# Gathering the source rows of a four-layer graph network partly during the degree counting

## The chip, the cores and the metric

The kernel runs on one core of a Trainium2 chip. The core has five engines with a queue of instructions each: TensorE (PE, matmul), VectorE (DVE), ScalarE (ACT), GpSimd (POOL) and SyncE (SP, which here only issues DMAs). They meet through semaphores. The metric is the device time of one execution in microseconds (us).

## The reference, cut to what matters

There are 100,000 nodes with 96 features each and 50,000 edges, sorted by destination. Four graph layers follow one another; each starts with a layer norm and a relu and ends with a residual sum. The first one is the one that matters here.

```python
h = jnp.maximum(_layernorm(x, axis=-1), 0.0)
x = x + _L0_gnn_ref(h, edge_index, edge_attr_32, ...)
# inside _L0_gnn_ref:
edge_input = jnp.concatenate([x[src], edge_attr], axis=-1)
messages = _gelu(edge_input @ mW1 + mb1) @ mW2 + mb2
gates = jax.nn.sigmoid(_gelu(edge_input @ gW1 + gb1) @ gW2 + gb2)
aggregated = jax.ops.segment_sum(messages * gates, dst, num_segments=x.shape[0])
combined = jnp.concatenate([x, aggregated], axis=-1)
h = x + (_gelu(combined @ uW1 + ub1) @ uW2 + ub2)
return layernorm(h) * ln_g + ln_b
```

The last layer also divides by square roots of the out- and in-degrees of the nodes, so the degrees are counted. `x[src]` is the gather that the change moves: for each of the 50,000 edges the row of 96 numbers of its source node, from the input `x`.

## The kernel before, in words

Edges are worked in 98 groups (`EG`) of 512 (four columns of 128, `G = 4`), nodes in 196 groups (`NG`) of 512. The stages run one after another, each as a software pipeline that `pipelined` writes out: each engine runs a list of (stage, lag) pairs, so that at step g it does the stage for group g minus lag. The first steps and the last are written out, and those between are a hardware loop over turns of six steps (`UNROLL`). Within an engine the order is that of the list, and a wait holds up all that is behind it on that engine.

Set-up. SP loads edges and weights, PE turns the edge lists, and DVE makes the columns `cols` and the index columns `at`. The semaphore `col_step` counts DVE's steps there; plane 0 of `at` holds the source nodes, and is done well before the fourth step.

Counting. For each of the 392 edge columns (`ET`) a step counts 128 edges in a table of 128 x 784 nodes, for sources and destinations: DVE's `one_hot` (L1275) makes two rows of 784 (`hot_lo`, a view of the tile `xd`) and one of 128 (`hot_hi`), ACT's `hot_rows` the other `hot_hi`, and PE's `count` (L1020) multiplies them into PSUM with four matmuls. Both tiles have two slots, so that DVE at step g waits until PE has counted step g-2. Then DVE makes the table `info` of first rows and roots of degrees (L1287 to L1325, `degree_roots`), and SP stores it as `info_d` (L472 to L475), for which POOL waits at L729. SP has nothing to do meanwhile but to wait at L472 and L473 for the table, and POOL waits for `info_out`.

Dense stage. For each node group it computes the first layer as though no edge ended at these nodes, and stores the rows (`t1`). PE's list is out1 of the group before, filler matmuls, `tr1`, filler, `z1`; ACT's is gelu1 of the group before, norm1, norm_y, evac1; DVE's has the sums, the moments and the roots. Beside this, POOL's `info_gather` (L736) makes four gathers for two edge columns in each of the 196 steps: two of the table (`got`), which SP keeps in `found` (`info_keep`, L493), and two of the source rows of `x`, from a slot of `xs` of which SP stores a part of `x_src` (`x_src_store`, L536). A gather (L724) is an indirect DMA that POOL issues for 128 rows. Indices come through `info_idx` (L483) for three steps at a time, one half of `idx`; SP waits there until the gathers that used that half have landed.

First edge layer (e0). It loads the rows of `x_src` four columns at a time, gathers the destination rows itself, and computes messages and sums. The other three layers come after it.

SP's dense list, in the order in which it works at each step:

```python
pipelined(sp, NG, [(info_idx, 0), (dense_load, 1), (x_src_store, 5), (info_keep, 6), (dense_store_x1, 8)])
```

Of the kernel before, what the change touches and what calls it, by code (L numbers as in the profile page):

```python
# [7 lines left out]
I32 = mybir.dt.int32  # L8
# [3 lines left out]
P = 128  # L12
# [4 lines left out]
G = 4  # L17
GE = G * P
EG = 98
ET = EG * G  # L20
E_PAD = EG * GE
NG = (N + GE - 1) // GE
# [4 lines left out]
NODE_STEPS = 66  # L27
WOVEN_FIRST = 18
BUSY = 384
HI, LO = 128, 784  # L30
SIDE = LO // 2
NEAREST = 1.5 * 2 ** 23
# [22 lines left out]
def need(eng, count, value):  # L55

    sem, base = (count.sem, count.base) if isinstance(count, Count) else (count, 0)
    if not isinstance(value, int) or value > 0:
        eng.wait_ge(sem, value + base)  # L59
# [21 lines left out]
def landed(g, slots, dmas=1):  # L81

    return 16 * dmas * (g.use(slots) + 1)


def freed(g, slots, dmas=1):

    return 16 * dmas * g.use(slots)


def ended(n, slots, s, dmas=1):

    return 16 * dmas * ((n - s + slots - 1) // slots)


def half(g):

    return g.c // GT % 2


def pipelined(eng, n, stages):


    most = max(stage[1] for stage in stages)
    last = max([n + most] + [stage[2] for stage in stages if len(stage) > 2])
    first = (most + 2 * UNROLL - 1) // UNROLL * UNROLL
    turns = (n - 1 - first) // UNROLL

    def step(g):
        for stage, lag, *always in stages:  # L110
            if g.turn is not None or (always and g.c < always[0]) or (not always and 0 <= g.c - lag < n):
                stage(g.shift(-lag))

    for i in range(first):
        step(Group(None, i))
    with eng.Fori(0, turns) as turn:
        for c in range(UNROLL):
            step(Group(turn, first + c))
    for i in range(first + turns * UNROLL, last):
        step(Group(None, i))  # L120
# [28 lines left out]
def build(nc, a, out):  # L149
    with ExitStack() as ctx:  # L150
        def sb(name, shape, dt=F32):
            return ctx.enter_context(nc.sbuf_tensor(name, shape, dt))

        def sem(name):
            return ctx.enter_context(nc.semaphore(name))
# [72 lines left out]


        idx = sb("idx", [P, 2, GT * G], I32)  # L230
        idx_out = sb("idx_out", [P, 2, GT * G], I32)
        got = sb("got", [P, 2, GT * GI, 2])
        now = sb("now", [P, 2, 2, GT * G])
# [90 lines left out]
        end_turned = sem("end_turned")  # L324
        carried = sem("carried")
        rows_found = sem("rows_found")
        n_weights = [0]


# [8 lines left out]
        def Phase(n, counts, slots):  # L338

            made = {}
            for name, per in counts.items():
                made[name] = so_far(name)
                passed[name] = made[name].base + n * per
            for name, (many, dmas, each) in slots.items():
                made[name] = []
                for k in range(many):
                    made[name].append(so_far(f"{name}{k}"))
                    passed[f"{name}{k}"] += ended((n + each - 1) // each, many, k, dmas)  # L350
            return made

        def more(name, k, by):

            passed[f"{name}{k}"] += by

        dn = Phase(NG, dict(norm=1, mx=1, my=1, t1=1, r1=1, z1=1, g1=1, u1=1, yx=1, xr=1, x1=1, norm_y=1),
                   dict(x_in=(6, 1, 1), x_out=(6, 1, 1), idx_in=(2, 1, GT),
                        got=(2, GI * GT, GT), kept=(2, 1, GT), xs=(6, GI, 1), c_out=(6, 1, 1)))
        dn["root"] = Count(sem("root_dn"))  # L360
        gathered = dict(idx_in=(2, 1, GT), xs=(6, G, 1), goes=(3, 1, 1), x_out=(3, 1, 1))
        edge_slots = dict(gathered, attr=(3, 1, 1))
# [61 lines left out]
        def _(sp):  # L424
# [44 lines left out]
            sp.wait_ge(goes_made, 1)  # L469
            sp.dma_start(goes_d[0:E_PAD].rearrange("(p t) -> p t", t=ET), st_goes[:]).then_inc(goes_out, 16)  # L470
            sp.dma_start(goes_d[E_PAD:E_PAD + 1].rearrange("(p t) -> p t", p=1), no_more[:, 0:1]).then_inc(goes_out, 16)
            sp.wait_ge(table_step, 7)  # L472
            sp.wait_ge(ns_made, 10)  # L473
            sp.dma_start(info_d.rearrange("(h l) c -> h (l c)", l=LO), info[:].rearrange("h l c -> h (l c)"))\
                .then_inc(info_out, 16)  # L475


            def idx_columns(ph, g, n, per, plane):
                k = per * (GT if g.turn is not None else min(GT, n - g.j))
                sp.dma_start(idx[:, half(g), 0:k], at[:, plane, bass.ds(g.j * per, k)])\  # L480
                    .then_inc(ph["idx_in"][half(g)].sem, 16)

            def info_idx(g):  # L483
                if g.c % GT == 0:
                    need(sp, dn["got"][half(g)], freed(g, 6, GI * GT))
                    sp.sem_inc(sp_turn, 1)
                    for i in range(GT):
                        was = g.shift(i)
                        need(sp, dn["xs"][was.at(6)], freed(was, 6, GI))
                        sp.sem_inc(sp_turn, 1)  # L490
                    idx_columns(dn, g, NG, GI, 0)

            def info_keep(g):  # L493
# [39 lines left out]
                sp.sem_inc(sp_turn, 1)  # L533
                sp.dma_start(node_view(out, node_start(g.j)), node_out[g.at(4)]).then_inc(nd["o_out"][g.at(4)].sem, 16)

            def x_src_store(g):  # L536
                need(sp, dn["xs"][g.at(6)], landed(g, 6, GI))
                sp.sem_inc(sp_turn, 1)
                sp.dma_start(x_src[bass.ds(g.j * GI * P, GI * P), :].rearrange("(c p) d -> p c d", p=P),
                             xs[:, g.at(6), 0:GI, :]).then_inc(dn["c_out"][g.at(6)].sem, 16)  # L540

            pipelined(sp, NG, [(info_idx, 0), (dense_load, 1), (x_src_store, 5), (info_keep, 6), (dense_store_x1, 8)])

            def gather_idx(ph, plane):
                def load(g):
# [69 lines left out]
                pipelined(sp, EG, stages)  # L615

            sp.wait_ge(goes_out, 32)
            for s in range(6):
                need(sp, dn["c_out"][s], ended(NG, 6, s))
            edge_phase(e0, t1, 1, 11)  # L620
            for s in range(3):
                need(sp, e0["x_out"][s], ended(EG, 3, s))
# [84 lines left out]
        def _(pool):  # L707
# [15 lines left out]
            def gather(into, table, indices, done):  # L723
                nc.gpsimd.indirect_dma_start(  # L724
                    out=into, out_offset=None, in_=table,
                    in_offset=bass.IndirectOffsetOnAxis(ap=indices, axis=0)).then_inc(done.sem, 16)

            pool.wait_ge(const_step, 1)
            pool.wait_ge(info_out, 16)  # L729
            pool.wait_ge(weights_in, 16 * n_weights[0])  # L730
# [5 lines left out]
            def info_gather(g):  # L736
                col = g.c % GT * GI
                need(pool, dn["idx_in"][half(g)], landed(g, 6))
                pool.sem_inc(pool_turn, 1)
                if col == 0:  # L740
                    need(pool, dn["kept"][half(g)], freed(g, 6))
                    pool.sem_inc(pool_turn, 1)
                for c in range(col, col + GI):
                    gather(got[:, half(g), c, :], info_d[:, :], idx[:, half(g), c:c + 1], dn["got"][half(g)])
                need(pool, dn["c_out"][g.at(6)], freed(g, 6))
                pool.sem_inc(pool_turn, 1)
                for c in range(GI):
                    gather(xs[:, g.at(6), c, :], a["x"][:, :], idx[:, half(g), col + c:col + c + 1], dn["xs"][g.at(6)])

            pipelined(pool, NG, [(info_gather, 0)])  # L750

            for ph, t in ((e0, a["x"]), (e1, t1)):
                if ph is e1:
# [468 lines left out]
        def _(dve):  # L1222
# [84 lines left out]
            def degree_roots(into, of, scratch, done):  # L1307
# [4 lines left out]
                def then(ins, step):  # L1312
# [11 lines left out]
                then(v.tensor_tensor(q, p, r, ALU.mult), 9)  # L1324
                then(v.scalar_tensor_tensor(out=into, in0=q, scalar=CUBE[2], in1=t, op0=ALU.add, op1=ALU.mult), 10)  # L1325

            x_flat = [b[:, :, :, :].rearrange("p s c d -> p (s c d)") for b in (xs, xd, hd)]
            degree_roots(info[:, :, 1], dego,
                         [b[0:HI, i * LO:(i + 1) * LO] for b in x_flat[0:2] for i in range(2)], ns_made)
            dve.wait_ge(weights_in, 16 * n_weights[0])  # L1330
            nc.vector.tensor_scalar(uw1[:, 1, :], uw1[:, 1, :], 0.5, None, ALU.mult)
            nc.vector.tensor_copy(gw2_wide[:], gw2[:, 0:1].broadcast_to([D + 1, D]))
# [393 lines left out]
```

## Time and profile before

| | |
|---|---|
| time, median of 3 runs | 6074.17 us (6067.67 to 6082.43) |
| span of the profiled execution | 6077.1 us |
| busy: PE, DVE, ACT, POOL | 4556.9, 4309.0, 3404.1, 3422.6 us |
| counting, about | 52 to 472 us |
| table and its store, about | 472 to 491 us |
| dense stage, about | 492 to 1643 us |
| first edge layer, about | 1643 to 2465 us |

The span is that of one execution, from its first to its last instruction, and is 2.9 us above the median. Busy times of engines overlap; which of them sets a stage's length is seen from what the others wait for in it.

### The profile page before, as it was taken

The numbers are of one execution on the slowest core, as the hardware profiler recorded it, in microseconds if no ns is written. First come the engines' busy times: TensorE is split into PE (matmuls) and PEld (weight loads), VectorE is DVE, ScalarE is ACT, GpSimd is POOL, SyncE is SP. The second block draws the span as 40 slices with busy tenths as digits, with TensorE's granted clock in tenths as the row PEclk, the third lists the DMA queues.
The fourth block names the chain that finished last, engine by engine and source line by source line (L and its number), as shares of the span: only waits on it lengthen the run. The fifth ranks groups of instructions, "written<-read, shape, count | busy, mean of one in ns | idle before, by whom it ended". The sixth has DMA issues, their size and how long they took to land. (4 is left out here: it accounts for less than half of the span.)

```text
span 6077.1 us, 114688 instructions
## 1 busy us (share of the span) xinstructions
PE 4556.9 (75%) x21763; PEld 2878.8 (47%) x21763; DVE 4309.0 (71%) x14291; ACT 3404.1 (56%) x8530; POOL 3422.6 (56%) x3543
## 2 busy tenths in 40 slices
PE   5777888888799999799999788878878884222222
PEld 2224555555444444455555566656656663222221
DVE  6887888888788888788887688878876663222222
ACT  4665666666699999566666455545545551111110
POOL 0005666666654443444443666466657776777777
PEclk9998999999999999899999788778879885555555
DMA  0002333333333443455555577656657773222222
GB/s 18 0 0 76 105 102 105 102 103 101 101 95 93 94 94 85 111 146 145 144 146 138 157 190 194 171 157 160 163 147 182 185 183 84 61 65 66 66 65 57
DMA packets 1144861, 677.31 MB, mean 111 GB/s; under 512 B 898422, under 2 KB 1096834, under 8 KB 1144745
## 3 DMA queue, kind: packets, MB, share of 16 engines
q1 hardware_dynamic: 1031784, 527.07, 31.8%
q0 software_dynamic: 112960, 148.99, 11.6%
q8 instruction: 37, 0.61, 0.0%
q14 instruction: 80, 0.65, 0.0%
HBM read 445.59 MB, written 232.61 MB: 112 GB/s over the span
## 5 line engine op out<-in xcount | busy, mean ns | idle before, releaser
L724 POOL DMA_INDIRECT xs<-t,idx x1176 | 1126.6, 958 | 912.1 <-DMA idx<-at 532.0
L1197 PE MATMUL bank<-ident,msg 128*96 128x128 f32 (+1 forms) x1568 | 304.9, 328 | 862.1 <-ACT msg L995 778.2
L724 POOL DMA_INDIRECT xs<-c,idx x784 | 761.6, 971 | 294.3 <-issue 233.2
L995 ACT ACTIVATE msg<-xs,now 128x96 f32<-128x96 f32 x784 | 229.2, 364 | 1069.0 <-DMA xs<-c,idx 718.6
L1044 PE MATMUL bank<-cols,before 128*128 128x384 f32 x1756 | 730.7, 518 | 17.3 <-DVE wu_out L1336 14.1
L1197 PEld LDWEIGHTS bank<-ident,msg 128*96 128x96 f32 (+1 forms) x1568 | 217.1, 162 | 1024.7 <-ACT msg L995 663.0
L1208 PE MATMUL bank<-w,aggT 96*128 96x96 f32 (+1 forms) x3136 | 551.4, 335 | 107.7 <-DVE aggT L1497 107.4
L1672 DVE SCALAR_TENSOR_TENSOR y<-bank,now,rows 128x96 f32<-128x96 f32 x392 | 97.2, 310 | 716.3 <-PE bank L1208 716.3
L724 POOL DMA_INDIRECT xd<-in_x_dram,idx x392 | 374.5, 955 | 397.9 <-DVE xn L1567 233.1
L1208 PEld LDWEIGHTS bank<-w,aggT 96*128 96x128 f32 (+1 forms) x3136 | 518.5, 250 | 132.4 <-issue 88.6
L724 POOL DMA_INDIRECT got<-info_d,idx x392 | 388.9, 992 | 242.1 <-DMA found<-got 136.5
L1497 DVE TENSOR_TENSOR_SCAN aggT<-goes,aggT,bank 96x512 f32<-96x512 f16 (+1 forms) x392 | 495.9, 1265 | 19.3 <-PE bank L1197 19.3
L825 ACT ACTIVATE hd<-xd,nmr,rstd 128x96 f32<-128x96 f32 x1176 | 449.8, 455 | 27.2 <-DVE nmr L1377 27.2
L811 POOL DMA_INDIRECT out_dram<-xn,idx_out x392 | 390.3, 996 | 119.3 <-issue 119.3
L724 POOL DMA_INDIRECT xs<-in_x_dram,idx x392 | 375.4, 958 | 119.5 <-issue 119.5
L1066 PE MATMUL bank<-uw,u 97*128 97x96 f32 x1568 | 319.4, 286 | 161.1 <-ACT u L878 161.1
L1025 PE MATMUL bank<-xd,hot_hi 128*128 128x392 f16 x1568 | 329.0, 333 | 98.2 <-DVE hot_hi L1281 89.7
L1066 PEld LDWEIGHTS bank<-uw,u 97*128 97x128 f32 x1568 | 238.3, 191 | 329.2 <-ACT u L878 222.4
L1038 PE MATMUL bank<-hsT,wu 96*96 96x512 f32 x588 | 369.6, 716 | 0.0
L1672 DVE SCALAR_TENSOR_TENSOR xn<-bank,now,rows 128x96 f32<-128x96 f32 x784 | 194.5, 310 | 207.4 <-PE bank L1208 197.5
L1279 DVE TENSOR_SCALAR xd<-iota_lo,lo_of 128x784 f16<-128x784 f16 x784 | 297.2, 421 | 58.2 <-PE bank L1025 35.2
L1044 PEld LDWEIGHTS bank<-cols,before 128*128 128x128 f32 x1756 | 302.8, 205 | 72.2 <-issue 17.7
(235 smaller groups left out, 11021.6 us busy)
## 6 DMA issues: line engine op xcount, KB each, us to landing
t<-xn SPq DMA_DIRECT2D x294, 192.0 KB, 2.3
xd<-t SPq DMA_DIRECT2D x294, 192.0 KB, 3.5
goes<-goes_d SPq DMA_DIRECT2D x392, 128.0 KB
xd<-in_x_dram SPq DMA_DIRECT2D x196, 192.0 KB
t<-xo SPq DMA_DIRECT2D x196, 192.0 KB
hd<-t SPq DMA_DIRECT2D x196, 192.0 KB
hs<-t SPq DMA_DIRECT2D x196, 192.0 KB
c<-xn SPq DMA_DIRECT2D x196, 192.0 KB
```

Source lines behind the costliest of these rows:

```text
L724: nc.gpsimd.indirect_dma_start(out=into, out_offset=None, in_=table, in_offset=bass.IndirectOffsetOnAxis(ap=indices, axis=0)).then_inc(don ...
L811: nc.gpsimd.indirect_dma_start(out=out[:, :], out_offset=bass.IndirectOffsetOnAxis(ap=idx_out[:, half(g), col + c:col + c + 1], axis=0), i ...
L825: ins = nc.scalar.activation(into[:, c, :], x[:, c, :], ACT.Relu, bias=nmr[:, b, q, c:c + 1], scale=rstd[:, b, q, c:c + 1])
L1025: ins = nc.tensor.matmul(bank[1 + 2 * which + side][0:HI, 0:SIDE], hot_hi[:, g.at(2), which, 0:HI], hot_lo[:, g.at(2), which, side * SIDE: ...
L1038: nc.tensor.matmul(into, w, x, start=True, stop=True).then_inc(done.sem, 1)
L1044: nc.tensor.matmul(bank[7][:, 0:columns], before[:], steady[:, 0:columns], start=True, stop=True)
L1066: nc.tensor.matmul(to, u1[:, g.at(2), e], uw2[:], start=True, stop=False)
L1197: ins = nc.tensor.transpose(bank[g.at(2)][0:m, c * P:(c + 1) * P], msg[:, g.at(2), c, 0:m], ident[:])
L1208: ins = nc.tensor.matmul(tok(bank[2 + g.at(2)], m)[:, c, :], aggT[0:m, g.at(3), c * P:(c + 1) * P], w2[:] if k == 0 else w3[:, k - 1, :], ...
L1279: nc.vector.tensor_scalar(hot_lo[:, g.at(2), which, :], iota_lo[:], lo_of[:, which, bass.ds(g.j, 1)], None, ALU.is_equal).then_inc(hot, 1)
L1497: nc.vector.tensor_tensor_scan(aggT[0:m, s, :], goes[0:m, s, 0:GE], source(g), aggT[0:m, before, GE - 1:GE], ALU.mult, ALU.add)\
L1672: ins = nc.vector.scalar_tensor_tensor(out=to, in0=u[:, c, 0:D], scalar=now[:, half(g), 1, col + c:col + c + 1], in1=rows[:, 1 + k, :], op ...
```

## The change

The source rows are no longer gathered in the dense stage, two columns a step. Of the 98 edge groups, the first 69 (`EARLY`) are gathered in a pipeline of their own on POOL and SP, four columns a group, that both engines run as soon as DVE's fourth column step is done, ahead of their wait for the table: POOL issues four gathers into one of six slots of `xs`, and SP stores the slot five steps later. The other 29 groups are taken one in each turn of six steps of the dense loop: SP loads 128 x 4 indices at the first step, POOL issues four gathers at the second, behind that step's two table gathers, SP waits for them and stores them at the fifth, and waits for that store at the sixth. All of them use slot 5 of `xs`. The dense loop on POOL now starts at step 18, as on SP. `degree_roots` gets other scratch tiles, since `xs` is in use. The diff shows, in this order, the shared lines, SP, POOL and DVE.

```diff
+DENSE_FIRST = 18
+EARLY = EG - (NG - 1 - DENSE_FIRST) // UNROLL
...
-def pipelined(eng, n, stages):
+def pipelined(eng, n, stages, first=None):
...
-    first = (most + 2 * UNROLL - 1) // UNROLL * UNROLL
+    first = first or (most + 2 * UNROLL - 1) // UNROLL * UNROLL
...
+        idx_late = sb("idx_late", [P, G], I32)
...
+        xg = Phase(EARLY, {}, dict(idx_in=(2, 1, GT), xs=(6, G, 1), c_out=(6, 1, 1)))
...
-                        got=(2, GI * GT, GT), kept=(2, 1, GT), xs=(6, GI, 1), c_out=(6, 1, 1)))
+                        got=(2, GI * GT, GT), kept=(2, 1, GT)))
...
+            def src_idx(g):
+                if g.c % GT == 0:
+                    for i in range(GT):
+                        was = g.shift(i)
+                        need(sp, xg["xs"][was.at(6)], freed(was, 6, G))
+                        sp.sem_inc(sp_turn, 1)
+                    idx_columns(xg, g, EARLY, G, 0)
+
+            def x_src_store(g):
+                need(sp, xg["xs"][g.at(6)], landed(g, 6, G))
+                sp.sem_inc(sp_turn, 1)
+                sp.dma_start(edge_view(x_src, g.j * GE), xs[:, g.at(6), :, :]).then_inc(xg["c_out"][g.at(6)].sem, 16)
+
+            sp.wait_ge(col_step, 4)
+            pipelined(sp, EARLY, [(src_idx, 0), (x_src_store, 5)])
+
             sp.wait_ge(table_step, 7)
             sp.wait_ge(ns_made, 10)
...
-                    for i in range(GT):
-                        was = g.shift(i)
-                        need(sp, dn["xs"][was.at(6)], freed(was, 6, GI))
-                        sp.sem_inc(sp_turn, 1)
...
+            def late_rows(g):
+                if g.turn is None:
+                    if g.c == 8:
+                        for s in range(6):
+                            need(sp, xg["c_out"][s], ended(EARLY, 6, s))
+                    return
+                late = Group(g.turn, 0, 1)
+                if g.c % UNROLL == 0:
+                    sp.dma_start(idx_late[:], at[:, 0, bass.ds((late.j + EARLY) * G, G)]).then_inc(late_idx, 16)
+                if g.c % UNROLL == 4:
+                    need(sp, late_xs, landed(late, 1, G))
+                    sp.sem_inc(sp_turn, 1)
+                    sp.dma_start(edge_view(x_src, (late.j + EARLY) * GE), xs[:, 5, :, :]).then_inc(late_out, 16)
+                if g.c % UNROLL == 5:
+                    need(sp, late_out, landed(late, 1))
+                    sp.sem_inc(sp_turn, 1)
-            pipelined(sp, NG, [(info_idx, 0), (dense_load, 1), (x_src_store, 5), (info_keep, 6), (dense_store_x1, 8)])
+            pipelined(sp, NG, [(info_idx, 0), (dense_load, 1), (late_rows, 0), (info_keep, 6), (dense_store_x1, 8)], DENSE_FIRST)
...
-            for s in range(6):
-                need(sp, dn["c_out"][s], ended(NG, 6, s))
...
+            def src_gather(g):
+                col = g.c % GT * G
+                need(pool, xg["idx_in"][half(g)], landed(g, 6))
+                pool.sem_inc(pool_turn, 1)
+                need(pool, xg["c_out"][g.at(6)], freed(g, 6))
+                pool.sem_inc(pool_turn, 1)
+                for c in range(G):
+                    gather(xs[:, g.at(6), c, :], a["x"][:, :], idx[:, half(g), col + c:col + c + 1], xg["xs"][g.at(6)])
+
+            pool.wait_ge(col_step, 4)
+            pipelined(pool, EARLY, [(src_gather, 0)])
...
-                need(pool, dn["c_out"][g.at(6)], freed(g, 6))
-                pool.sem_inc(pool_turn, 1)
-                for c in range(GI):
-                    gather(xs[:, g.at(6), c, :], a["x"][:, :], idx[:, half(g), col + c:col + c + 1], dn["xs"][g.at(6)])
-            pipelined(pool, NG, [(info_gather, 0)])
+            def late_gather(g):
+                if g.turn is not None and g.c % UNROLL == 1:
+                    need(pool, late_idx, landed(Group(g.turn, 0, 1), 1))
+                    pool.sem_inc(pool_turn, 1)
+                    for c in range(G):
+                        nc.gpsimd.indirect_dma_start(
+                            out=xs[:, 5, c, :], out_offset=None, in_=a["x"][:, :],
+                            in_offset=bass.IndirectOffsetOnAxis(ap=idx_late[:, c:c + 1], axis=0)).then_inc(late_xs, 16)
+            pipelined(pool, NG, [(info_gather, 0), (late_gather, 0)], DENSE_FIRST)
...
             degree_roots(info[:, :, 1], dego,
-                         [b[0:HI, i * LO:(i + 1) * LO] for b in x_flat[0:2] for i in range(2)], ns_made)
+                         [x_flat[0][0:HI, 0:LO], x_flat[0][0:HI, LO:2 * LO], x_flat[1][0:HI, 1024:1024 + LO],
+                          hsT[:].rearrange("p s e -> p (s e)")[0:HI, 0:LO]], ns_made)
```

## Rows read from the trace of the kernel before

**Rows 1.** Busy time by stretch: start:end, length, then each engine, clock, DMA.
```profile
46.00:482.00 436.00, 329.59 (x1570) 122.23 (x1570) 375.71 (x1202) 278.45 (x784) 0.00 (x0) 0.99 0.00 0
600.00:1000.00 400.00, 340.41 (x1819) 215.57 (x1819) 329.24 (x1255) 277.60 (x699) 273.11 (x280) 1.00 0.39 104
```

**Rows 2.** Timeline where counting begins and ends: start, duration, instruction, idle before.
```profile
47.91 0.36 DVE L1260 TENSOR_SCALAR in_tab<-cols 128x392 f32<-128x392 f32 x1
...
472.52 0.57 DVE L1290 COPY xn<-bank 128x392 f32<-128x392 f32 x1 [0.93 <-PE bank L1025]
...
490.99 0.33 SPq L474 DMA_DIRECT2D info_d<-hdT  x1
...
495.25 1.15 POOL L732 DMA_INDIRECT end_info<-info_d,end_dst  x1 [491.22 <-DMA idx<-at]
```

**Rows 3.** Groups of instructions by line, 60 to 470 us: count, busy, mean ns, idle before.
```profile
L1279 DVE TENSOR_SCALAR xd<-iota_lo,lo_of 128x784 f16<-128x784 f16 x769 | 291.5, 421 | 56.0 <-PE bank L1025 33.2 <-issue 6.6
```

**Rows 4.** Timeline of one pair of steps in counting.
```profile
199.82 0.76 DVE L1279 TENSOR_SCALAR xd<-iota_lo,lo_of 128x784 f16<-128x784 f16 x2 [0.23 <-PE bank L1025]
...
200.88 0.83 PE L1025 MATMUL bank<-xd,hot_hi 128*128 128x392 f16 x4 [0.32 <-DVE hot_hi L1281]
...
201.96 0.76 DVE L1279 TENSOR_SCALAR xd<-iota_lo,lo_of 128x784 f16<-128x784 f16 x2 [0.23 <-PE bank L1025]
```

**Rows 5.** Timeline of a step of the dense stage, PE, ACT and DVE.
```profile
1001.00 0.68 ACT L878 ACTIVATE u<-bank,bias 96x512 f32<-96x512 f32 x1 [1.19 <-PE bank L1038]
...
1003.92 0.63 DVE L1405 BATCH_NORM_STATS2 mv<-bank 128x6 f32<-128x192 f32 x2 [0.51 <-PE bank L1067]
...
1004.91 0.59 ACT L873 ACTIVATE hdT<-bank 96x512 f32<-96x512 f32 x1 [0.52 <-PE bank L1053]
...
1005.56 1.10 PE L1038 MATMUL bank<-hdT,uw 96*96 96x512 f32 x2
...
1011.25 1.10 PE L1038 MATMUL bank<-hdT,uw 96*96 96x512 f32 x2
```

**Rows 6.** Groups by line of ACT, 600 to 1500 us.
```profile
L878 ACT ACTIVATE u<-bank,bias 96x512 f32<-96x512 f32 x156 | 106.4, 682 | 189.8 <-PE bank L1038 187.4 <-issue 2.4
```

**Rows 7.** Timeline of POOL in the dense stage.
```profile
1012.87 0.94 POOL L724 DMA_INDIRECT got<-info_d,idx  x1 [2.66 <-DMA found<-got]
...
1017.85 0.94 POOL L724 DMA_INDIRECT got<-info_d,idx  x1 [0.30 <-issue]
```

**Rows 8.** Timeline of SP's queue in the dense stage.
```profile
1009.74 0.52 SPq L499 DMA_DIRECT2D found<-got  x1
...
1019.67 0.35 SPq L506 DMA_DIRECT2D xd<-in_x_dram  x1
```

**Rows 9.** DMA issues: queue, count, KB each, median us from issue to landing.
```profile
t<-xn SPq DMA_DIRECT2D x294, 192.0 KB, 2.3
xd<-t SPq DMA_DIRECT2D x294, 192.0 KB, 3.5
...
end_info<-info_d,end_dst POOLq DMA_INDIRECT x1, 3.2
```

**Rows 10.** Timeline of DVE and POOL where gathers and DVE operations meet.
```profile
1007.80 1.16 POOL L724 DMA_INDIRECT xs<-in_x_dram,idx  x1 [0.30 <-issue]
...
1008.17 0.56 DVE L1437 TENSOR_TENSOR xn<-xn,rows 128x384 f32<-128x384 f32 x1
...
1010.34 0.17 DVE L1351 TENSOR_SCALAR var<-mv 128x8 f32<-128x8 f32 x1
...
1033.41 0.21 DVE L1351 TENSOR_SCALAR var<-mv 128x8 f32<-128x8 f32 x1
...
1038.56 0.94 POOL L724 DMA_INDIRECT xs<-in_x_dram,idx  x1 [0.30 <-issue]
1039.10 0.40 DVE L1351 TENSOR_SCALAR var<-mv 128x8 f32<-128x8 f32 x1
...
1644.36 1.00 POOL L724 DMA_INDIRECT xd<-in_x_dram,idx  x1 [22.06 <-DMA idx<-at]
```

More of the change, by code:

```diff
@@ L326, in build @@
         rows_found = sem("rows_found")
+        late_idx = sem("late_idx")
+        late_xs = sem("late_xs")
+        late_out = sem("late_out")
         n_weights = [0]
@@ L471, in _, with idx_columns @@
             sp.dma_start(goes_d[E_PAD:E_PAD + 1].rearrange("(p t) -> p t", p=1), no_more[:, 0:1]).then_inc(goes_out, 16)
+            def idx_columns(ph, g, n, per, plane):
+                k = per * (GT if g.turn is not None else min(GT, n - g.j))
+                sp.dma_start(idx[:, half(g), 0:k], at[:, plane, bass.ds(g.j * per, k)])\
+                    .then_inc(ph["idx_in"][half(g)].sem, 16)
+            def src_idx(g):
[11 more added lines that the diff above has]
+            pipelined(sp, EARLY, [(src_idx, 0), (x_src_store, 5)])
             sp.wait_ge(table_step, 7)
@@ L475, in _ @@
                 .then_inc(info_out, 16)
[L478 to L481, printed above, removed]
             def info_idx(g):
@@ L534, in node_store @@
                 sp.dma_start(node_view(out, node_start(g.j)), node_out[g.at(4)]).then_inc(nd["o_out"][g.at(4)].sem, 16)
[L536 to L540, printed above, removed]
-            pipelined(sp, NG, [(info_idx, 0), (dense_load, 1), (x_src_store, 5), (info_keep, 6), (dense_store_x1, 8)])
+            def late_rows(g):
[15 more added lines that the diff above has]
+            pipelined(sp, NG, [(info_idx, 0), (dense_load, 1), (late_rows, 0), (info_keep, 6), (dense_store_x1, 8)], DENSE_FIRST)
             def gather_idx(ph, plane):
@@ L1325, in degree_roots @@
                 then(v.scalar_tensor_tensor(out=into, in0=q, scalar=CUBE[2], in1=t, op0=ALU.add, op1=ALU.mult), 10)
-            x_flat = [b[:, :, :, :].rearrange("p s c d -> p (s c d)") for b in (xs, xd, hd)]
+            x_flat = [b[:, :, :, :].rearrange("p s c d -> p (s c d)") for b in (xd, hd)]
             degree_roots(info[:, :, 1], dego,
-                         [b[0:HI, i * LO:(i + 1) * LO] for b in x_flat[0:2] for i in range(2)], ns_made)
+                         [x_flat[0][0:HI, 0:LO], x_flat[0][0:HI, LO:2 * LO], x_flat[1][0:HI, 1024:1024 + LO],
+                          hsT[:].rearrange("p s e -> p (s e)")[0:HI, 0:LO]], ns_made)
             dve.wait_ge(weights_in, 16 * n_weights[0])
```

## The prediction

> **What bounds the kernel now.** I read the busy time by stretches first [rows 1]. The kernel is a row of stages: set-up to 46 us, counting to 482 us, a tail in which DVE makes the degree table, then the dense stage, then the two edge layers. The change touches counting and dense only. POOL has no instruction in the 436 us of counting; in dense it is busy for 273 of 400 us, less than PE, DVE and ACT.
>
> Next the join of the stages [rows 2]. SP issues the table's store at 490.99, when DVE has made it, and POOL's first gather comes after 491.22 us of idling. Nothing of the dense stage runs before the table is there, so what lengthens counting lengthens the kernel one for one.
>
> Then each stage's own limit.
>
> Counting [rows 3, 4]. One step is two one-hot rows of 784 and one of 128 on DVE, then four matmuls. In the timeline DVE starts step A at 199.82 and step A+2 at 201.96: 2.14 us for a pair. DVE works 375.71 of 436 us (86% [rows 1]) and in each pair waits 0.23 us for PE; PE waits 0.32 us for DVE. The chain is DVE of step A (from 199.82), PE of step A (from 200.88), DVE of step A+2 (201.96), and the same one step later. DVE is in every link and has 0.23 us of slack in 2.14.
>
> Dense [rows 5]. The pair of L1038 matmuls starts at 1005.56 and 1011.25: 5.69 us a step. The chain through it: L1038 ends, ACT's gelu has waited 1.19 us for it; PE's out1 of the next step, filler, transposes; ACT's evacuation, which waited 0.52 us for the transposes; L1038 again, which needs the evacuation. PE and ACT hand it to each other. DVE itself waits 0.51 us for PE (the row of 1003.92). No POOL instruction and no x_src transfer is in the chain. From 600 to 1500 us there are 156 gelus [rows 6], 5.77 us a step; only 196 x 0.08 = 16 us of the stage is over the chain's own pace.
>
> **The change, part by part.**
>
> *Removed from dense:* 392 gathers and 196 x_src stores. Each gather takes 0.94 us, and four take from 1012.87 to 1017.85 [rows 7], 1.25 us each, so POOL gives up 276 x 1.25 = 345 us of the stage. Nobody in the chain waited for them: worth 0, at best the 16 us above.
>
> *Added to dense:* 29 rounds of one index load, four gathers, one store of 192 KB, and two waits in SP's queue. POOL's half-round starts 3.1 us after SP's store of found (1009.74 to 1012.87), since its gathers wait for that slot [rows 7, 8]. In such a half the late gathers follow four info gathers: 1012.87 + 4 x 1.25 + 4 x 1.25 = 1022.9, and with 3.2 us to land (the gather of end_info [rows 9]) about 1026. SP reaches its wait in that step after the load at 1019.67, so it stands there about 6 us. Behind it stand the x1 store of that step, about 6 us late, and the load of the next, due one step on at 1025.4 and issued about 1027.3. The load has room: it is issued when DVE, three steps behind SP, has freed its slot, and read two steps later, 11.4 us, of which it needs 3.5 to land [rows 9]: 8 us of slack against 2 us. The x1 store fills one of six slots, wanted again steps later. The second wait, for the late store, comes one step after that store is due; with 2.3 us to land it costs about 1 us, and SP's store of found comes 2 us late, for which POOL has room (its other half needs only 6 x 1.25 = 7.5 of 17 us). So 0 here. If the stall went over 8 us, each us more would cost 1 us in each of 29 rounds.
>
> *Added to counting:* 276 gathers, 23 index loads, 69 stores. SP stands idle there until 490.99, POOL until 495.25. The gates open when DVE's fourth column step ends, at 48.3 (the row of 47.91 [rows 2]), and with an index load of some 3 us gathering starts about 51; counting ends at 472.5, when DVE takes the counts (the row of 472.52). Alone, 276 x 1.25 = 345 us, ending at 396: hidden.
>
> But POOL and DVE do stand in each other's way, and the trace of dense shows it [rows 10]. The same small DVE operation takes 0.17 us at 1010.34, with no gather about, and 0.40 us at 1039.10, 0.54 us into the gather of 1038.56. It ends with that gather. I read it as a hold of up to 0.24 us in each gather, in which an operation of this kind can't begin; at 1033.41, where a gather begins, it takes 0.21: a second hold, of 0.04 us. The other way too: the gather at 1007.80 took 1.16 us, 0.22 more, while a two-input DVE operation ended just ahead of the one of 1008.17, which began right behind it. So POOL is served in the gap between two operations in a row. At 1644.36 a gather among DVE's copies and casts in a row took 1.00 us, 0.06 more.
>
> That the one-hot rows belong to the kind that collides is by the nearest rows: 784 elements in 0.42 us, against 0.56 us for 384 with two inputs (the row of 1008.17): they go at several times its pace [rows 3, 10], and one kind of operation, a tensor_scalar, they share with the one that was held. The Trainium skill ("SBUF — State Buffer", Who interferes with whom) says that DVE operations in a two-port mode, tensor_scalar and copies, and GpSimd share one port pair and that the later one waits in full; the trace agrees, with 0.40 us for 0.17 and 1.16 for 0.94 [rows 10].
>
> *Price.* A hold of 0.24 us falls on a DVE that works 86% of the time: (0.24 + 0.04) x 0.86 = 0.24 us a gather, 276 x 0.24 = 66 us of DVE delay. Not all of it moves the end. A delay in the first step of a pair moves both chains; one in the second is kept by its own chain until the 0.23 us of slack is used, and the next delay in the first gives that back. With delays equally spread three of four move the end: 66 x 0.75 = 50 us. Upper bound: both holds always, 0.28 us a gather, all on the path, 77 us. Lower bound: the holds meet only DVE's idle time, 0 (0.23 us idle per pair is nearly one hold, so I can't exclude it).
>
> The gathers are slowed too: each asks twice and may find a one-hot row of about 0.38 us in progress; half of it, 86% of the time, twice: 0.33 us. Pitch 1.25 + 0.33 = 1.58, 276 x 1.58 = 436 us, from 51 to about 487. The table is ready at 491 + 50, so the new queue on SP, which must empty before the table's store, still does. There are about 50 us to spare; a pitch above 1.78 us would use them up.
>
> *The rest* (index scratch, other scratch for the roots, one wait fewer before the first edge layer) is a few instructions: 0.
>
> Sum: 0 + 0 + 50. The span was 6077.1 us, 2.9 us above the median of the three runs; 6074.2 + 50 = 6124 us.
>
> **The rivals.**
>
> *Starved gathers (slower by more).* If POOL is not served between one-hot rows but only when DVE waits for PE, it gets one gap a pair. A gather that needs one gap takes 2.14 us: 421/2.14 = 197 are done when counting ends at 472, and 79 x 1.25 = 99 us follow; with 19 us of table work beside, the table is stored 80 us late. With two gaps a gather: 98 done, 178 x 1.25 = 222 us follow, 203 us late. For it: one-hot rows overlap with no gap, as two-input operations don't. Against: the gather of 1644.36 [rows 10]. Time 6154 to 6277. The Trainium skill ("SBUF — State Buffer", A bandwidth-pool intuition) tells of a GpSimd DMA of about 620 ns that takes about 3100 ns beside a DVE copy; by that figure, an estimate, it would go this way: 276 x 3.1 = 856 us against 421. What is seen here are waits of 0.06 to 0.23 us [rows 10].
>
> *Hidden anyway (same).* The holds fall on DVE's waits, or PE takes the delay up: 6064 to 6086.
>
> *Faster.* The 16 us by which dense exceeds its chain come from gathers that stall DVE (0.40 for 0.17 us), and go with them, while counting loses less than that: 6058 to 6062. It decides only where counting loses under 4 us. Against it: DVE waits for PE in every step of dense.
>
> *The late waits starve the loads (does not hide what it says).* SP stands more than 8 us in a round, say 10: 29 x 2 = 58 us in dense, 6132. Against: the working above.
>
> **How the numbers follow.** My forecast, counting 20 to 77 us longer, has 0.62; starved gathers 0.13; late waits 0.04; hidden 0.13; faster 0.08. About 0.2%, 12 us, can be told from no change. Slower by more than that: 0.62 + 0.13 + 0.04 = 0.79; within: 0.13; faster: 0.08. The likeliest case alone spans 6094 to 6151. For 8 in 10 I add the hidden case nearly whole and the lower half of the starved: 6070 to 6205.
>
> **What would show it.** Right: the dense pitch stays 5.69 us; one-hot rows in counting show longer means than 0.42 us while POOL gathers; counting ends 30 to 80 us after 472; gathers there last 1.1 to 1.4 us and are over before the table is. Wrong: gathers of counting that go on after DVE's table (starved); counting still ending at 472 (hidden); a dense pitch that changes; PE's clock falling in counting with PE's longer waits, which I leave out because it was 0.99 with the waits of now [rows 1].

## The result, and the profile after

The changed kernel took 6085.57 us (median of 15 runs, 6079.03 to 6095.69) beside 6071.69 us for the kernel before on the same chip (15 runs, 6067.67 to 6085.2): a ratio of 1.0021 [1.0014, 1.0029], 13.9 us slower. The forecast was 50 us slower.

The stretches of counting and dense in the changed kernel first: start:end, length, then busy time and instructions of PE, PEld, DVE, ACT and POOL, TensorE's granted clock, DMA share and GB/s. They answer to [rows 1]; of counting the part up to the end of the early gathers is shown.

```profile
46.00:402.00 356.00, 262.34 (x1252) 97.32 (x1252) 315.01 (x957) 223.11 (x628) 266.49 (x276) 1.00 0.35 76
600.00:1000.00 400.00, 340.70 (x1798) 215.95 (x1798) 325.20 (x1243) 275.35 (x693) 177.77 (x184) 0.99 0.29 80
```

The first of these stretches in the kernel before:

```profile
46.00:402.00 356.00, 273.68 (x1304) 101.34 (x1304) 306.92 (x994) 232.15 (x654) 0.00 (x0) 1.00 0.00 0
```

While POOL gathers, DVE is busy 8.1 us more and does 37 instructions fewer, and PE does 52 matmuls fewer. The clock stays at 1.00, so PE is not slower: it is fed later. Dense goes nearly at its old rate, 1798 matmuls in 400 us against 1819; the few that are missing come up below.

The groups of DVE in counting (40 to 600 us) of the changed kernel: count, busy, mean ns of one, idle just before. They answer to [rows 3].

```profile
L1325 DVE TENSOR_SCALAR xd<-iota_lo,lo_of 128x784 f16<-128x784 f16 x784 | 321.4, 451 | 54.6 <-PE bank L1071 54.2 <-DVE lo_of L1317 0.2
L1327 DVE TENSOR_SCALAR hot_hi<-iota_hi,hi_of 128x128 f16<-128x128 f16 x392 | 98.8, 252 | 0.0
```

The same line where no gathers run (404 to 470 us), and then the gathers themselves (count, KB, issue to landing):

```profile
L1325 DVE TENSOR_SCALAR xd<-iota_lo,lo_of 128x784 f16<-128x784 f16 x125 | 47.4, 421 | 10.9 <-PE bank L1071 10.9
```
```profile
L753 POOL DMA_INDIRECT xs<-in_x_dram,idx x276 | 267.0, 967 | 131.5 <-issue 83.8
```

A one-hot row takes 421 ns without gathers, as before, and 451 ns over all of counting. The short row has gone from 248 to 252 ns. So DVE was delayed by 784 x 30 ns + 392 x 4 ns = 25 us, 0.09 us for each of the 276 gathers. A gather took 0.967 us, against 0.94 in [rows 7].

Where counting ends, and the store of the table, in the timeline and in the list of DMA issues (they answer to [rows 2]):

```profile
486.22 0.57 DVE L1336 COPY xn<-bank 128x392 f32<-128x392 f32 x1 [0.93 <-PE bank L1071]
```
```profile
L502 SPq DMA_DIRECT2D info_d<-hdT x1: 339/339/339, 504.7 to 504.7; - x1
L753 POOL DMA_INDIRECT xs<-in_x_dram,idx x276: 940/944/1136, 51.7 to 401.6; - x138
```

Counting ends 13.7 us later than the 472.52 of [rows 2], and the table is stored 13.7 us later than 490.99. The early gathers start between 51.7 and 401.6, at a pitch of 349.9/275 = 1.27 us, so the last one is over some 84 us before counting ends.

DVE's rows alone, from the first to the last of counting, in the kernel before and in the changed one (columns as above; overlapping instructions count once in a busy time):

```profile
52.45:471.59 419.14, 328.16 (x1564) 121.42 (x1564) 361.06 (x1176) 278.34 (x784) 0.00 (x0) 1.00 0.00 0
52.85:485.29 432.44, 327.62 (x1564) 121.44 (x1564) 378.01 (x1176) 278.44 (x784) 265.88 (x275) 1.00 0.29 63
```

Counting is 13.3 us longer. Of the 25 us by which the rows are longer, DVE's busy time shows 17: the other 8 are overlap, since in every other step the first row now begins while the short row before it is still ending. DVE's idle time falls from 58.1 to 54.4 us, 3.6 less.

One stretch of the timeline shows when a gather costs DVE something and when not (changed kernel, DVE and POOL; x2 is a pair of rows):

```profile
251.22 0.76 DVE L1325 TENSOR_SCALAR xd<-iota_lo,lo_of 128x784 f16<-128x784 f16 x2 [0.33 <-PE bank L1071]
251.54 0.94 POOL L753 DMA_INDIRECT xs<-in_x_dram,idx  x1 [0.30 <-issue]
251.90 0.25 DVE L1327 TENSOR_SCALAR hot_hi<-iota_hi,hi_of 128x128 f16<-128x128 f16 x1
252.11 0.89 DVE L1325 TENSOR_SCALAR xd<-iota_lo,lo_of 128x784 f16<-128x784 f16 x2
252.79 1.03 POOL L753 DMA_INDIRECT xs<-in_x_dram,idx  x1 [0.30 <-issue]
253.35 0.97 DVE L1325 TENSOR_SCALAR xd<-iota_lo,lo_of 128x784 f16<-128x784 f16 x2 [0.19 <-PE bank L1071]
```

The gather of 251.54 begins while a pair of rows is under way: it takes its 0.94 us and the pair its 0.76. The pair of 252.11 begins 0.57 us into that gather, inside the hold that [rows 10] showed: it takes 0.89, 0.13 more. The pair of 253.35 begins 0.56 us into the gather of 252.79 (a gather of 1.03 us): 0.97, 0.21 more.

All of the trace says the same when each row's start is set against the gather that is under way. Of the 784 long rows, 155 began 0.54 to 0.72 us into a gather: they took 583 ns on average, 0.16 us more than the others, which took 419. Of the short ones, 78 began 0.67 to 0.69 us into one and took 0.04 us more. No other row was longer: neither the 149 long ones that began in the first 0.1 us of a gather (421 ns) nor the 154 that began 0.2 to 0.4 us into one and so were under way 0.54 us into it (418 ns). That is 155 x 0.16 + 78 x 0.04 = 28 us; the others are a little shorter, which leaves the 25.

Dense, in ACT's timeline of the changed kernel (it answers to [rows 5]) and SP's waits from 600 to 1600 us (us in total, times, longest):

```profile
1640.76 0.68 ACT L924 ACTIVATE u<-bank,bias 96x512 f32<-96x512 f32 x1 [1.19 <-PE bank L1084]
1646.45 0.68 ACT L924 ACTIVATE u<-bank,bias 96x512 f32<-96x512 f32 x1 [1.19 <-PE bank L1084]
```
```profile
SPq L567 <- DMA xs<-in_x_dram,idx_late: 88.6, 29, 4.8
SPq L571 <- DMA x_src<-xs: 0.8, 3, 0.5
```

The step is still 5.69 us, with ACT's wait of 1.19 us in it. From the table's store to the last start of yg, dense takes 1148.6 us (504.7 to 1653.3), 1.3 more than before (490.99 to 1638.3). The instructions of yg, before and after (count, shortest/median/longest ns, first to last start):

```profile
L863 ACT ACTIVATE yg<-bank,nmr,rstd x784: 410/420/436, 515.3 to 1638.3; 128x96 f32<-128x96 f32 x196
L909 ACT ACTIVATE yg<-bank,nmr,rstd x784: 412/420/437, 525.5 to 1653.3; 128x96 f32<-128x96 f32 x196
```

The first group comes 20.8 us after the store in place of 24.3, and from the first to the last it is 1127.8 us in place of 1123.0. The clock accounts for these 4.8 us: it was granted at 0.50 (1.2 GHz in place of 2.4) in six short stretches of this part, in three before, and the step in which it fell took 1.8 us longer each time, 3 x 1.8 = 5.4 us in all.

```profile
726.10:729.50 3.40, 3.40 (x14) 2.63 (x14) 1.80 (x9) 1.40 (x5) 0.51 (x1) 0.50 0.41 119
```

The other kernels below with the same late rounds have two to four such stretches, and those without late rounds three or four, so no run ties them to the change.

SP stood at its new first wait for 88.6 us in 29 rounds, 3.1 us a round, and the loads did not feel it: in the round of this timeline the loads of xd stand 5.74 us apart.

```profile
1034.79 0.35 SPq L525 DMA_DIRECT2D xd<-in_x_dram  x1
...
1038.35 0.39 SPq L568 DMA_DIRECT2D x_src<-xs  x1
...
1040.53 0.35 SPq L525 DMA_DIRECT2D xd<-in_x_dram  x1
```

The two profiled executions end only 4.4 us apart (spans of 6081.5 and 6077.1), although the changed one is 15 us behind when dense ends: the edge layers, which the change doesn't touch, went some 11 us faster in that one execution. The executions of one kernel differ by more than that (17.5 us among the 15 of before), so the medians are what counts: 13.9 us, which is what counting lost.

### The profile page after: what moved, and what is told of

It is laid out like the page before. It is cut to its first block and busy times, and to the rows that moved or that the text cites. A ratio compares the mean times of both kernels' runs of the same rounds, so it can differ in the third digit from the quotient of the medians.

```text
span 6081.5 us, 114524 instructions
## 1 busy us (share of the span) xinstructions
PE 4529.4 (74%) x21763; PEld 2859.5 (47%) x21763; DVE 4323.0 (71%) x14291; ACT 3401.7 (56%) x8530; POOL 3418.3 (56%) x3543
## 5 line engine op out<-in xcount | busy, mean ns | idle before, releaser
L1325 DVE TENSOR_SCALAR xd<-iota_lo,lo_of 128x784 f16<-128x784 f16 x784 | 321.4, 451 | 54.6 <-PE bank L1071 54.2
L753 POOL DMA_INDIRECT xs<-in_x_dram,idx x276 | 267.0, 967 | 131.5 <-issue 83.8
```

Of the source, the lines that this page charges most:

```text
L753: nc.gpsimd.indirect_dma_start(out=into, out_offset=None, in_=table, in_offset=bass.IndirectOffsetOnAxis(ap=indices, axis=0)).then_inc(don ...
L1325: nc.vector.tensor_scalar(hot_lo[:, g.at(2), which, :], iota_lo[:], lo_of[:, which, bass.ds(g.j, 1)], None, ALU.is_equal).then_inc(hot, 1)
```

## The experiments

The theory after the result: POOL's gathers, not their traffic, delay counting; the size depends on how many of DVE's instructions begin inside a hold, and so on the order and pace of its loop. The rivals: the traffic does it; the price is a fixed amount per gather (A); removal in dense pays something back. Four kernels went with one set of runs of the kernel before (27 runs, median 6067.42 us), three with another (21 runs, 6067.67 us).

### The early gathers replaced by plain loads

From the changed kernel, POOL's src_gather is gone and SP loads the rows instead:

```diff
-                    gather(xs[:, g.at(6), c, :], a["x"][:, :], idx[:, half(g), col + c:col + c + 1], xg["xs"][g.at(6)])
...
+                sp.dma_start(xs[:, g.at(6), :, :], edge_view(a["x"], g.j * GE)).then_inc(xg["x_in"][g.at(6)].sem, 16)
```

> The changed kernel, but the 276 gathers of the counting stage are replaced by 69 plain loads that SP issues, of 512 rows of x in a row into the same slots of xs, with the same stores behind them; so the rows of these 69 groups are not those of the source nodes. The bytes that move during counting are the same, POOL does nothing there. Theory (the gathers hold up DVE's one-hot rows while POOL makes their descriptors): counting ends at 472 to 473 us as before, the mean one-hot row is 0.42 us again, and the time is that of the kernel before, 0 plus or minus 5 us. Rival (the traffic into and out of the tiles is what slows DVE or PE): counting ends near 486 us and the time stays 14 us above the kernel before.

Measured: 6069.49 us, ratio 0.9999 [0.9990, 1.0008]. DVE's rows from 52 to 378 us and the table's store:

```profile
L1310 DVE TENSOR_SCALAR xd<-iota_lo,lo_of 128x784 f16<-128x784 f16 x610 | 231.2, 421 | 45.3 <-PE bank L1056 42.8
```
```profile
L499 SPq DMA_DIRECT2D info_d<-hdT x1: 339/339/339, 490.1 to 490.1; - x1
```

With as many bytes moved in counting the rows take 421 ns and the table is on time. The loss is the gathers' own. The late rounds of dense, which this kernel keeps, cost nothing that shows in a time known to 5 or 6 us either way.

### No source rows at all

From the kernel before, dense without its gathers of x and its x_src stores:

```diff
-                for c in range(GI):
-                    gather(xs[:, g.at(6), c, :], a["x"][:, :], idx[:, half(g), col + c:col + c + 1], dn["xs"][g.at(6)])
...
-            pipelined(sp, NG, [(info_idx, 0), (dense_load, 1), (x_src_store, 5), (info_keep, 6), (dense_store_x1, 8)])
+            pipelined(sp, NG, [(info_idx, 0), (dense_load, 1), (info_keep, 6), (dense_store_x1, 8)])
```

> The kernel before, with the source rows left out altogether: no gathers of x and no stores of x_src in the dense stage, and the first edge layer loads 512 rows of x in a row where it loaded x_src, so it works on other rows. Theory (the dense stage is a chain of PE and ACT that never waits for POOL): the dense stage keeps its length, 1145 us to within 5, and the time is that of the kernel before to within 8 us. Rival (the gathers cost the dense stage something, which the change gives back and so hides part of a larger loss in counting): the time falls by 10 to 35 us, the difference between the 50 us that I priced counting at and the 14 us that were measured.

Measured: 6060.47 us, ratio 0.9995 [0.9986, 1.0004]: 3 us less with 5 or 6 either way by the ratio, 7 less by the medians. The instructions of yg:

```profile
L847 ACT ACTIVATE yg<-bank,nmr,rstd x784: 411/419/437, 511.8 to 1634.5; 128x96 f32<-128x96 f32 x196
```

From the table's store at 490.9 to the last start is 1143.6 us, 3.7 less than before, but 3.4 of them lie ahead of the first group, which comes 20.9 us after the store (24.3 before; 20.8 to 24.5 in the other kernels, whose dense stage gathers source rows, 29 groups or all 98). From the first start to the last it is 1122.7 us against 1123.0. So taking the whole of this work out of dense, all 98 groups where the change moves 69, is worth nothing in its steps and at most some 4 us in all. The rival that 10 to 35 us are paid back falls.

### Three slots for the one-hot rows, before and after

In the kernel before, and then in the changed one, DVE may run two steps ahead of PE instead of one:

```diff
-        hot_hi = sb("hot_hi", [P, 2, 2, P], F16)
+        hot_hi = sb("hot_hi", [P, 3, 2, P], F16)
...
+        hot_lo.append(xn[:].rearrange("p s c d -> p (s c d)")[:, 0:LO].bitcast(F16)
+                      .rearrange("p (w n) -> p w n", w=2))
...
-                need(dve, counted, g.j - 1)
+                need(dve, counted, g.j - 2)
```

> The kernel before, with three slots instead of two for the one-hot tiles of the counting stage (the third lies in xn), so that DVE and ACT run two steps ahead of PE's count and not one. Theory (counting is a latency chain of DVE and PE with 0.23 us of idle time on DVE in each pair of steps of 2.14 us): the idle time goes, a step takes 0.92 to 1.0 us in place of 1.07, counting ends 27 to 58 us earlier, and the time falls to 6015 to 6045. Rival (PE or the port is the limit of the stage, not the chain): the time stays within 8 us.

> The changed kernel with the same three slots in counting. Theory (the gathers delay DVE by 25 us in all, 0.09 each, of which the idle time of the two-slot chain took up 11): without that idle time nearly all of the delay reaches the end, and this kernel is 20 to 28 us slower than the kernel before with three slots. Rival (the delay that reaches the end does not depend on the slack): again 12 to 16 us slower than it. Second rival (with a third slot the delays are absorbed by the longer queue ahead of PE): under 6 us slower.

The kernel before with three slots: 5980.19 us, ratio 0.9853 [0.9838, 0.9868], some 88 us less. DVE's pairs of rows and the table's store:

```profile
199.77 0.79 DVE L1282 TENSOR_SCALAR xd<-iota_lo,lo_of 128x784 f16<-128x784 f16 x2
...
200.60 0.79 DVE L1282 TENSOR_SCALAR xd<-iota_lo,lo_of 128x784 f16<-128x784 f16 x2
```
```profile
L1028 PE MATMUL bank<-xd,hot_hi 128*128 128x392 f16 x996 | 206.9, 331 | 0.0
```
```profile
L477 SPq DMA_DIRECT2D info_d<-hdT x1: 326/326/326, 397.6 to 397.6; - x1
```

The step falls from 1.07 us to 0.83, PE shows no idle time before its matmuls any more, and the table comes 93 us earlier. That is more than was expected, and more than DVE's idle time (0.23 us in a pair of steps [rows 4], 45 us in 196 pairs; 58 us in all): rows in an unbroken run also overlap, and a step of three rows takes 0.83 us, its rows starting 0.33, 0.33 and 0.17 us after one another. DVE sets this pace. The ends of matmuls are modelled in a profile; their starts lie 0.17 us apart within a step and 0.32 us from the last of one step to the first of the next, so PE could go faster.

The changed kernel with three slots: 6055.36 us, ratio 0.9983 [0.9974, 0.9992], 75 us more than the one above. All the theories missed this by a wide margin. Its DVE and POOL:

```profile
200.90 1.36 POOL L756 DMA_INDIRECT xs<-in_x_dram,idx  x1 [0.30 <-issue]
201.32 0.77 DVE L1328 TENSOR_SCALAR xd<-iota_lo,lo_of 128x784 f16<-128x784 f16 x2
202.15 0.77 DVE L1328 TENSOR_SCALAR xn<-iota_lo,lo_of 128x784 f16<-128x784 f16 x2
202.56 1.35 POOL L756 DMA_INDIRECT xs<-in_x_dram,idx  x1 [0.30 <-issue]
...
397.38 0.97 DVE L1374 SCALAR_TENSOR_TENSOR hdT<-xd,hsT 128x784 f32<-128x784 f32 x1
```
```profile
L505 SPq DMA_DIRECT2D info_d<-hdT x1: 451/451/451, 481.1 to 481.1; - x1
```

Here DVE loses next to nothing: its step is 0.83 us with gathers and without. The gathers lose: 1.35 us each, one in every two steps (1.66 us). About 198 of 276 are done when counting ends at 380 us ((380 - 51)/1.66); the other 78 follow at 1.25 us, 97 us, to about 478. DVE has made the table at 398, but its store stands in SP's queue behind the last early rows and is issued at 481.1, 83 us late. This is what the rival of the starved gathers forecast, a queue that outlasts counting, but not its mechanism: DVE waits for PE no longer, less than 1 us in all of counting, and each gather is served all the same, only later.

### Three slots, and only as many early groups as fit

From the kernel above, 48 early groups gather; the rows of the other 21 are stored as copies:

```diff
+FIT = 48
...
-            pipelined(pool, EARLY, [(src_gather, 0)])
+            pipelined(pool, FIT, [(src_gather, 0)])
...
+            for g in range(FIT, EARLY):
+                sp.dma_start(edge_view(x_src, g * GE), xs[:, 0, :, :]).then_inc(late_out, 16)
```

> The changed kernel with three slots in counting and 48 groups gathered early in place of 69; the other 21 of them aren't gathered, their rows of x_src are copies of one group's rows that SP stores. With 69 groups the gathers went on to 479 us while counting was over at 380, and the table, which SP stores behind them, came at 481. Theory (there the gathers wait and DVE doesn't: the loss is only the queue that outlasts counting): 192 gathers at 1.66 us end near 370, the table is stored at 398 to 405, and the time is within 8 us of the kernel before with three slots, about 0.986 of the kernel before. Rival (the gathers also slow counting, by 0.05 to 0.09 us each): 10 to 17 us above that, 0.988 or more.

Measured: 5977.65 us, ratio 0.9850 [0.9835, 0.9865]:

```profile
L510 SPq DMA_DIRECT2D info_d<-hdT x1: 339/339/339, 397.8 to 397.8; - x1
L760 POOL DMA_INDIRECT xs<-in_x_dram,idx x192 | 257.5, 1341 | 105.3 <-issue 54.0 <-DVE at L1322 47.1 <-DMA idx<-at 4.3
```

The 192 gathers are as slow (1.34 us), but they end in time, and the table is stored at 397.8, as with three slots and no early gathers, whose ratio was 0.9853. So the loss was the queue that outlasted counting.

### The short row first

From the changed kernel, the order of DVE's three rows in a step:

```diff
+                nc.vector.tensor_scalar(hot_hi[:, g.at(2), 1, :], iota_hi[:], hi_of[:, 1, bass.ds(g.j, 1)], None,
+                                        ALU.is_equal).then_inc(hot, 1)
                 for which in range(2):
                     nc.vector.tensor_scalar(hot_lo[:, g.at(2), which, :], iota_lo[:],
                                             lo_of[:, which, bass.ds(g.j, 1)], None, ALU.is_equal).then_inc(hot, 1)
-                nc.vector.tensor_scalar(hot_hi[:, g.at(2), 1, :], iota_hi[:], hi_of[:, 1, bass.ds(g.j, 1)], None,
-                                        ALU.is_equal).then_inc(hot, 1)
```

> The changed kernel, with DVE making the short one-hot row of 128 ahead of the two of 784 in each counting step; same instructions, other order. Theory A (an operation of DVE waits only if it begins inside the 0.24 us that a gather holds, for what is left of it; with about 2.8 starts in a us that is 0.08 us a gather whatever the order): 18 to 30 us of delay on DVE's rows, 10 to 18 us on the time. Theory B (the gathers fall into step with the loop, so that what they hit depends on the order): the delay on DVE's rows lies outside 18 to 30 us, and the time is less than 8 or more than 20 us above the kernel before.

Measured: 6073.95 us, ratio 1.0009 [1.0000, 1.0018], 5.5 us more than before.

```profile
L1327 DVE TENSOR_SCALAR xd<-iota_lo,lo_of 128x784 f16<-128x784 f16 x784 | 308.8, 436 | 0.1
L1324 DVE TENSOR_SCALAR hot_hi<-iota_hi,hi_of 128x128 f16<-128x128 f16 x392 | 99.8, 254 | 51.8 <-PE bank L1071 31.6 <-issue 7.2
```
```profile
L502 SPq DMA_DIRECT2D info_d<-hdT x1: 338/338/338, 497.0 to 497.0; - x1
```

In this order the rows take 419 and 255 ns where no gathers run (410 to 470 us). So the same gathers now delay DVE by 784 x 17 ns = 13 us, not 25, and the table by 6.0. The delay isn't a fixed amount per gather: it hangs on where DVE's instructions begin. Set against the gathers again, 91 long rows in place of 155 were held, all but two begun 0.54 to 0.57 us into a gather, and took 0.16 us more each, as in the changed kernel; no short row was. Another 45 long rows began at 0.52 to 0.54 us and went free, so the hold starts about there. What falls of theory A is its even spread, the same count of meetings whatever the order; that an operation waits only if it begins inside the hold is what the traces show.

### Half of the gathers

From the changed kernel, two gathers in place of four per early group, their two columns stored twice:

```diff
-                for c in range(G):
+                for c in range(2):
                     gather(xs[:, g.at(6), c, :], a["x"][:, :], idx[:, half(g), col + c:col + c + 1], xg["xs"][g.at(6)])
```

> The changed kernel with two gathers in each of the 69 early groups in place of four, and both halves of the group's rows of x_src stored from the same two columns; so half of those rows are other rows. Theory (a price for each gather): 138 gathers end near 230 us, DVE's rows are delayed by 10 to 15 us in all, counting ends 5 to 9 us later than in the kernel before, and the time is 4 to 11 us above it. Rival (a price for having gathers in counting at all, or one that piles up only past the slack of the chain): nothing, under 3 us, or the full 14.

Measured: 6077.3 us, ratio 1.0016 [1.0007, 1.0025], 9.7 us more than before.

```profile
L1327 DVE TENSOR_SCALAR xd<-iota_lo,lo_of 128x784 f16<-128x784 f16 x784 | 309.1, 436 | 59.8 <-PE bank L1073 59.6
L1329 DVE TENSOR_SCALAR hot_hi<-iota_hi,hi_of 128x128 f16<-128x128 f16 x392 | 98.5, 251 | 0.0
```
```profile
L504 SPq DMA_DIRECT2D info_d<-hdT x1: 338/338/338, 497.8 to 497.8; - x1
```

DVE's delay is 784 x 15 ns + 392 x 3 ns = 13 us for 138 gathers, 0.09 us each as with 276, and the table comes 6.8 us late, half of 13.7. The rows that met a hold are half as many too: 76 long ones, 0.16 us each, and 39 short ones. With one order of instructions the price goes with the number of gathers. The time alone, 4 to 15 us more, would leave the rival of the full 14 standing; the trace does not.

## Why the prediction was right or wrong, step by step

**What was removed from dense: 0, at best 16 us.** Right. The step stays 5.69 us, and from the first group to the last the kernel without any of this work takes 1122.7 us against 1123.0. The 16 us by which dense exceeds its chain don't come from these gathers.

**The late rounds: 0.** Right as to the cost. SP stood 3.1 us a round at its first wait and 4.8 at most, where some 6 was worked out, and at the second 0.8 us in all where 1 us a round was allowed. The 8 us of slack were never used up.

**Counting is longer because the gathers hold DVE.** The mechanism is shown: the rows are longer while gathers run (459 ns from 60 to 400 us, 421 after them), the delay is gone with plain loads of the same bytes, and halved with half of the gathers. So the side was right.

**The price was wrong, and this is the step that failed.** Its three terms beside what they measured:

- DVE's delay, "(0.24 + 0.04) x 0.86 = 0.24 us a gather", 66 us: measured 0.09 us a gather, 25 us. The step charged the whole hold to a DVE that is busy 86% of the time. But a hold stops only an instruction that is about to begin, and at most for about what is left of it; one under way goes on. In the trace 155 long rows met one, 0.56 to a gather, and lost 0.16 us each. The second hold, of 0.04 us at a gather's start, did not touch the rows (421 ns for the 149 that began there). Starts spread evenly would have come near by luck: 3/1.07 x 0.24 = 0.67 of them in each hold, half of it lost, 22 us in all; with the short row first the same sum would be 9 us too high.
- The share that reaches the end, 0.75: measured 13.7/25 = 0.55, and 0.46 and 0.52 in the kernels with the short row first and with half of the gathers. The slack was larger than the 0.23 us in a pair that the step worked with: DVE's idle time was 58 us, 0.30 a pair, and, as rows can also overlap, an unbroken pair of steps takes 1.66 of the 2.14 us. In the changed kernel 8 us of the 25 went into overlap and 3.6 into the waits.
- The gathers' slowing, 0.33 us each: measured 0.02 (0.967 against 0.944). They were to find a row in progress and wait for it; the gather of 251.54 found one and did not wait. So they ended at 402.5 and not at 487, and the 50 us to spare ahead of the table's store were never in danger.

With the measured terms the sum reads 25 x 0.55 = 14 us. That is no test of it, as the 0.55 is itself read from the table's delay; what agrees by itself is the 13.7 us by which the table is late and the 13.9 of the medians. Of the signs that the prediction gave, the unchanged step of dense, the longer rows and the gathers that end before the table came; counting 30 to 80 us longer and gathers of 1.1 to 1.4 us did not.

**The rivals.** Hidden fell as a mechanism, since counting ends 13.7 us later and the interval excludes 0; but its range of times, 6064 to 6086, holds the measured one, and that of the forecast case, 6094 to 6151, does not. Faster fell with the dense stage. The starved gathers did not come in this kernel. With three slots their consequence came, gathers of 1.35 us and a table that waits 83 us for their queue, but not for the reason given: the prediction had them served only in the gaps in which DVE waits for PE, and without those gaps they still went on, one in two steps.

The Trainium skill ("SBUF — State Buffer", Who interferes with whom) says that whichever of DVE in a two-port mode and GpSimd issues first has the shared port pair for its whole instruction, and the other is blocked. The runs agree that the two block each other, in either direction (451 ns for 421; 1.35 us for 0.94), and differ on the whole instruction: the gather of 251.54 took 0.94 us beside a row in progress, and a gather of 0.94 us holds DVE for some 0.24 of them. Of the two figures that the prediction took as agreeing, the 1.16 us stood beside a two-input operation and not beside one of these. Its estimate by the Trainium skill's figure for a DMA beside a DVE copy ("SBUF — State Buffer", A bandwidth-pool intuition), 856 us of gathering, did not come true: they took 351.

**What stays open.** What splits DVE's delay into waits, overlap and longer counting (the waits shrank by 3.6 us here and by 6.3 with the short row first, and with half of the gathers they grew by 1.6); how gathers and rows come to step together, which sets how many rows begin in a hold; what decides, with three slots, that it is POOL that waits; and why a table 83 us late cost 75 us there. No run here separates these.

## What to carry to other kernels

A delay read from one pair of rows is the price of one meeting. Before multiplying it, count the meetings: how many instructions begin inside the hold, and how much of it is left then. Check this from both engines, since either may be the one that waits. Work moved into an idle engine's time also leaves a queue behind it: compare when that queue empties with what stands behind it, again for each faster version of the host stage. And where two engines each wait for the other in every step, as DVE and PE did in [rows 4], a third buffer can be worth more than a move of work: here 88 us, and with it the kernel beats both of the kernels compared.

## What was not expected of the hardware

- A gather holds DVE only in part of its time: only rows that began 0.54 to 0.72 us into one were longer, by 0.16 us for the long ones.
- Either engine may be the one that pays: with DVE waiting 0.2 to 0.3 us for PE in each pair of steps, a gather took 0.967 us and DVE lost 0.09 us to it; with DVE's rows in an unbroken run it took 1.35 us and DVE lost next to nothing.
- DVE's rows in a run overlap: three rows that take 421, 421 and 248 ns in the kernel before took 0.83 us a step when nothing made DVE wait.
- The order of three instructions alone changed the loss from 25 to 13 us of DVE time, with the same gathers: 91 long rows met a hold and not 155.
